# Reordering five attention queues of a fused attention and expert kernel on one Trainium2 core

**Trace summary.** One profiled execution on the slowest core, in us unless ns is written; L12 is line 12 of the kernel. 1 busy time (PEld: TensorE's weight loads), 2 busy tenths in 40 slices (PEclk: granted clock), 3 DMA queues, 4 the chain that ended last, 5 costly groups with the idle time before them and its releaser, 6 DMA issues.

```text
span 303.2 us, 11901 instructions
## 1 busy us (share of the span) xinstructions
PE 234.2 (77%) x4583; PEld 187.0 (62%) x4583; DVE 199.5 (66%) x716; ACT 173.6 (57%) x341; POOL 123.8 (41%) x147
## 2 busy tenths in 40 slices
PE   0955887876886886895895896656999989999980
PEld 0633455454554564564564664535899979999970
DVE  3984358686687578578579569568688954555550
ACT  3289295592583494485286285004376767777730
POOL 8858400400450360270270180072465773555561
PEclk9995699997998999899599599685599999999996
DMA  7993000000020020020020020012785745454400
GB/s 201 311 337 98 2 3 4 2 3 3 28 85 2 2 110 2 2 108 4 2 109 4 0 83 32 0 56 89 207 243 157 268 133 154 132 138 133 138 17 0
DMA packets 17460, 25.81 MB, mean 85 GB/s; under 512 B 2748, under 2 KB 13118, under 8 KB 17411
## 3 DMA queue, kind: packets, MB, share of 16 engines
q1 hardware_dynamic: 13616, 16.12, 18.7%
q0 software_dynamic: 3360, 8.73, 8.0%
q10 hardware_dynamic: 434, 0.27, 0.5%
HBM read 14.78 MB, written 10.78 MB: 84 GB/s over the span
## 4 chain that ended last, share of the span: by engine, by line
PE 56%; DVE 21%; issue 10%; ACT 4%; DMA 4%; POOL 2%; POOLq 1%; DVEq 0%; SPq 0%; ACTq 0%
PE bank L1163 9%; PE bank L1304 9%; PE bank L1313 8%; PE bank L1213 4%; DVE probs L733 4%; PE bank L1114 3%; DVE z_t L799 3%; PE bank L1120 2%; PE bank L1129 2%; PE bank L1147 2%; ACT h_t L479 2%; PE bank L1188 2%; PE bank L1116 2%; PE bank L1199 2%; PE bank L1108 2%
## 5 line engine op out<-in xcount | busy, mean ns | idle before, releaser
L389 POOL TENSOR_TENSOR guess<-var,minus_half 128x4 f32<-128x4 f32 x8 | 8.3, 1038 | 120.9 <-DVE var L646 120.9
L1163 PE MATMUL bank<-q_m,k_t 64*64 64x256 f32 x512 | 39.1, 424 | 21.8 <-DVE probs L733 15.3
L733 DVE TENSOR_TENSOR probs<-bank,causal 128x512 f32<-128x512 f32 x64 | 42.7, 687 | 20.0 <-PE bank L1163 19.8
L437 POOL DMA_INDIRECT out_dram<-q_m,slot_token x39 | 39.0, 1001 | 29.9 <-DVE q_m L1023 22.6
L1304 PE MATMUL bank<-q_m 128*128 128x128 f32 x312 | 43.1, 283 | 0.2 <-ACT q_m L581 0.2
L1313 PE MATMUL bank<-q_m,v_m 128*128 128x128 f32 x312 | 41.3, 276 | 0.0
L498 ACT ACTIVATE q_m<-q_t,slot_head 128x512 f32<-128x512 f32 x64 | 40.6, 709 | 0.2
L410 POOL DMA_INDIRECT sorted_rows<-row_buf,slot_i x32 | 34.8, 1087 | 13.5 <-issue 6.4
L1304 PEld LDWEIGHTS bank<-q_m 128*128 128x128 f32 x312 | 39.7, 199 | 0.6 <-issue 0.6
L1313 PEld LDWEIGHTS bank<-q_m,v_m 128*128 128x128 f32 x312 | 38.2, 193 | 0.0
L1163 PEld LDWEIGHTS bank<-q_m,k_t 64*64 64x64 f32 x512 | 18.2, 143 | 30.6 <-DVE probs L733 16.6
(11 more groups left out here) (205 smaller groups left out, 455.5 us busy)
## 6 DMA issues: line engine op xcount, KB each, us to landing
v_m<-sorted_rows SPq DMA_DIRECT2D x23, 196.0 KB, 2.4
x_all<-in_L_attn_x_dram SPq DMA_DIRECT2D x16, 128.0 KB, 4.3
w_all<-in_L_ffn_W_dram SPq DMA_DIRECT2D x1, 2048.0 KB, 10.0
probs<-sorted_rows SPq DMA_DIRECT2D x10, 196.0 KB, 3.3
sorted_rows<-zeros SPq DMA_DIRECT2D x8, 196.0 KB
q_m<-sorted_rows SPq DMA_DIRECT2D x6, 196.0 KB, 2.4
out_dram<-q_m,slot_token POOLq DMA_INDIRECT x39, 2.3
sorted_rows<-row_buf,slot_i POOLq DMA_INDIRECT x32
```

Of the source, the lines that this page charges most:

```text
L437: pool.indirect_dma_start(out_rows, bass.IndirectOffsetOnAxis(ap=slot_token[ring][:], axis=0), y_row[ring], None, bounds_check=B * T - 1, ...
L733: V.tensor_tensor(probs[:, s, b, part], score_bank[part][:].rearrange("p (n t) -> p n t", n=2), causal[:].rearrange("p a t -> p (a t)").un ...
L1163: last = mm(score_bank[part][L * half:L * half + L, 4 * L * n:4 * L * n + 4 * L], k_t[par][rows, tok:tok + L], q_m[par][rows, 4 * half:4 * ...
```

**Timings so far.**

- time, median of 3: 305.03 us (303.11 to 305.82)
- profiled execution: its own time, its span: 305.03 us, 303.2 us
- busy PE, DVE, ACT, POOL: 234.2 us (77%), 199.5 (66%), 173.6 (57%), 123.8 (41%)
- chain that ended last, by engine: PE 56%, DVE 21%, issue 10%, ACT 4%, DMA 4%, POOL 2%

**Task.**

```python
h = layernorm(x) * (1 + ca) + sa
q, k, v = split(h @ w_attn)                 # q, k = elu(q) + 1, elu(k) + 1
S_t = S_{t-1} + k_t v_t^T ; z_t = z_{t-1} + k_t
y_t = (q_t S_t) / (q_t . z_t + 1e-6)        # for each of 16 heads
x = x + ga * (y @ w_proj)
h = layernorm(x) * (1 + cb) + sb
e = argmax(h @ Wg + bg)
out = x + gb * (gelu(h @ W1[e]) @ W2[e])
```

**Patch.** The steps of the five queues are written out for all groups in one new order. The front of a group is now spread over two steps: norm and `h_t` of group g+2 belong to step g, the rest of group g+1 too. The state sums (`core_sums`) are separated from the across-chunk products. Logits, ranks and totals move from bank F0 to bank F2 (for all groups but the last). `v_n` and `k_n` hold 128 tokens in partitions, so values and turned keys take four matmuls each where there were sixteen, and the sums contract 64 rows and write 32 x 32. GpSimd applies scale and shift of the second norm to the rows, VectorE no longer does (except for the last group). VectorE's chain semaphore is replaced by one semaphore for each sequence of small operations, so that these can be interleaved with others.

```diff
-        k_n = [sb(f"k_n{n}", [P, CHUNKS, C]) for n in range(2)]
-        v_n = [sb(f"v_n{n}", [P, CHUNKS, L]) for n in range(2)]
+        k_n = [sb(f"k_n{n}", [P, GT, C]) for n in range(2)]
+        v_n = [sb(f"v_n{n}", [P, GT, C]) for n in range(2)]
...
# GpSimd
+            def route_norm(r):
+                row = row_buf[r % 2]
+                pool.wait_ge(norm2_ready, r + 1)
+                for t in range(GT):
+                    last = nc.gpsimd.tensor_scalar(row[:, t, 0:C], row[:, t, C:2 * C], mean2[:, t:t + 1],
+                                                   rstd2[:, t:t + 1], ALU.subtract, ALU.mult)
+                last.then_inc(plain_ready, 1)
+            def route_modulate(r, part):
+                h2 = row_buf[r % 2][:, :, 0:C].rearrange("p (b s) c -> p b s c", b=B)
+                pool.wait_ge([plain_ready, scaled][part], r + 1)
+                nc.gpsimd.tensor_tensor(h2, h2, mod_bc[:, :, 2 - part, :].unsqueeze(2).broadcast_to([P, B, 2, C]),
+                                        [ALU.mult, ALU.add][part]).then_inc([scaled, h2_ready][part], 1)
+            def step(g):
+                # placed: 2 <= g; route: 1 <= g < G
+                scatter(g-2, 0); root(g-1); scatter(g-2, 1); norm(g-1); modulate(g-1, 0); modulate(g-1, 1)
+                scatter(g-2, 2); scatter(g-2, 3)
# ScalarE, step(g)
+                relu_q, exp_q, relu_k, exp_k (g+1); masked_q(g+1, 0), (g+1, 1); front_v(g+1); masked_q(g+1, 2)
+                route_turned(g-1); masked_q(g+1, 3); front_kn(g+1); front_norm(g+2); front_ht(g+2); front_rden(g+1)
# VectorE, step(g)
+                spread(g-1, 1..2); probs(g, 0, 1, both); newton(g-1, 1); state(g, 1); newton(g-1, 2..4)
+                elu_q(g+1); probs(g, 1, 0, both); y(g, 0); elu_k(g+1); state(g, 2); probs(g, 1, 1, 0); y(g, 1)
+                state(g, 3); probs(g, 1, 1, 1); scan(g+1, 0..1); y(g, 2); qz(g+1); argmax(g-1, 1); state(g+1, 0)
+                argmax(g-1, 2); y(g, 3); argmax(g-1, 3..4); den(g+1, 0); argmax(g-1, 5); den(g+1, 1); argmax(g-1, 6)
+                core_rows(g); probs(g+1, 0, 0, both); slots(g-1, 1); x1(g); slots(g-1, 2); den(g+1, 2); slots(g-1, 3)
+                stats(g); slots(g-1, 4..7); spread(g, 0)
+            def core_rows(g):          # the wait and the row update that were in core_x1
+                dve.wait_ge(scattered[g % 2], 16 * GT * (g // 2) + 16 * (g % 2))
...
# TensorE
+            def front_v(f):
+                for t in range(GT):
+                    last = mm(F0[:, t * P:(t + 1) * P], h_t[:, t * P:(t + 1) * P], wqkv[:, 2 * C:3 * C],
+                              start=True, stop=True)
+            def front_kt(f):
+                for t in range(GT):
+                    last = nc.tensor.transpose(F1[:, t * P:(t + 1) * P], k_t[f % 2][:, t * P:(t + 1) * P], ident[:])
+            def step(g):
+                sums(g, 0); across(g, 0); q(g+1); k(g+1); scores(g, 1, 0); within(g, 0); sums(g, 1); across(g, 1)
+                v(g+1); scores(g, 1, 1); within(g, 1); sums(g, 2); across(g, 2); kt(g+1); sums(g, 3); across(g, 3)
+                turn(g-1); within(g, 2); within(g, 3); logits(g-1, F2); den(g+1); scores(g+1, 0, 0); proj(g)
+                rank(g-1, F2); scores(g+1, 0, 1); front_x(g+2); inv(g+1)
```

More of the change, by code:

```diff
@@ L407, in route_scatter @@
+            def route_scatter(r, t):
                 pool.wait_ge(gate_rows, 2)
                 pool.wait_ge(slots_ready, r + 1)
[L409 to L424, removed]
@@ L426, in _ @@
-            for r in range(G - 1):
-                route(r)
-            route_scatter(G - 2, 0, [0])
+                pool.indirect_dma_start(sorted_rows, bass.IndirectOffsetOnAxis(ap=slot_i[r % 2][:, t:t + 1], axis=0),
+                                        row_buf[r % 2][:, t, :], None).then_inc(scattered[r % 2], 16)
+            def step(g):
+                route = 1 <= g < G
+                placed = 2 <= g
+                if placed:
+                    route_scatter(g - 2, 0)
+                if route:
+                    route_root(g - 1)
+                if placed:
+                    route_scatter(g - 2, 1)
+                if route:
+                    route_norm(g - 1)
+                    route_modulate(g - 1, 0)
+                    route_modulate(g - 1, 1)
+                if placed:
+                    route_scatter(g - 2, 2)
+                    route_scatter(g - 2, 3)
@@ L429, in _ @@
+            for g in range(G):
+                step(g)
+            route_scatter(G - 2, 0)
             route_root(G - 1)
-            route_scatter(G - 2, 0, [1])
+            route_scatter(G - 2, 1)
             def rows_out(n, ring):
@@ L463, in front_norm @@
             def front_norm(f):
[L465 to L468, removed]
+                if f in (0, 2):
+                    act.wait_ge(norm_ready, 1 + f // 2)
+                wait_ge(act, xt_mm, f)
                 for t in range(GT):
                     n = GT * f + t
-                    last = nc.scalar.activation(xhat[:, t:t + 1, :], x_all[:, bass.ds(n, 1), :], ACT.Identity,
-                                                bias=shift[:, bass.ds(n, 1)], scale=rstd[:, bass.ds(n, 1)])
+                    last = nc.scalar.activation(xhat[:, t:t + 1, :], x_all[:, n:n + 1, :], ACT.Identity,
+                                                bias=shift[:, n:n + 1], scale=rstd[:, n:n + 1])
                 last.then_inc(xhat_ready, 1)
@@ L492, in front_exp, with masked_q @@
                 nc.scalar.activation(exp_k[:], relu_k[:], ACT.Exp, scale=-1.0).then_inc(ek_ready, 1)
-            def masked_q(f, par, slots):
+            def masked_q(f, part):
+                if f == 0:
+                    act.wait_ge(quad_ready, 1)
                 act.wait_ge(q_ready, f + 1)
[L497 to L501, removed]
-                act.wait_ge(v_mm, f + 1)
[L503 to L512, removed]
+                for a in range(2 * part, 2 * part + 2):
+                    last = nc.scalar.activation(q_m[f % 2][:, a, :], q_t[f % 2][:], ACT.Copy,
+                                                scale=slot_head[:, a:a + 1])
+                last.then_inc(qm_ready, 1)
@@ new lines, in front_v @@
+            def front_v(f):
+                if f == 0:
+                    act.wait_ge(masks, 5)
+                act.wait_ge(v_mm, f + 1)
+                nc.scalar.activation(v_n[f % 2][:], F0[:].rearrange("p (t c) -> p t c", t=GT), ACT.Copy)
+                for n in range(2):
+                    for half in range(2):
+                        for a in range(2):
+                            at = HD * (2 * half + a)
+                            last = nc.scalar.activation(
+                                v_m[f % 2][L * half:L * half + L, n:CHUNKS:2, a, :].rearrange(
+                                    "p t (q r) -> p t q r", q=QUADS)[:, :, :, at:at + HD],
+                                F0[L * n:L * n + L].rearrange("p (t q r) -> p t q r", t=GT, q=QUADS)[:, :, :, at:at + HD],
+                                ACT.Copy)
@@ L513, in front_v, with front_kn @@
                 last.then_inc(v_ready, 1)
-            def front_kn(f, par):
+            def front_kn(f):
                 act.wait_ge(kt_mm, f + 1)
[L517 to L522, removed]
@@ L530, in route_turned @@
                 nc.scalar.activation(h2_t[:], F0[:], ACT.Copy).then_inc(h2t_ready, 1)
-            def step(g, par, chain, front=True, norm=True, route=True):
-                f, fpar = g + 1, 1 - par
+            def step(g):
+                front = 0 <= g + 1 < G
+                ahead = 0 <= g + 2 < G
+                route = 1 <= g < G
                 if front:
[L535 to L538, removed]
+                    front_relu_q(g + 1)
+                    front_exp_q(g + 1)
+                    front_relu_k(g + 1)
+                    front_exp_k(g + 1)
+                    masked_q(g + 1, 0)
+                    masked_q(g + 1, 1)
+                    front_v(g + 1)
+                    masked_q(g + 1, 2)
                 if route:
@@ L541, in step @@
                 if front:
[L542 to L545, removed]
+                    masked_q(g + 1, 3)
+                    front_kn(g + 1)
+                if ahead:
+                    front_norm(g + 2)
+                    front_ht(g + 2)
                 if front:
-                    front_rden(f, fpar)
+                    front_rden(g + 1)
             act.wait_ge(var_ready, 1)
             nc.scalar.activation(root[:, HEAD], var[:, HEAD], ACT.Sqrt).then_inc(root_ready, 1)
[L551 to L570, removed]
+            for g in range(-2, G):
+                step(g)
             nc.scalar.activation(gelu_warm[:], c_col[:, 0:1], ACT.Gelu_apprx_tanh)
@@ L770, in route_stats @@
                 for t in range(GT):
-                    last = V.bn_stats(stats2[:, t, :], row_buf[par][:, t, C:2 * C])
-                if not isinstance(r, int) or r:
-                    dve.wait_ge(plain_ready, r)
-                chain.link(last)
```

(219 more changed lines are left out.)

432 lines of the change are left out of this document (210 added, 222 removed).

**Estimate beforehand.** The prediction took the attention stage to be bound by the queues' handover order: 1.1 + 1.4 + 1.0 = 3.5 us a step, 2.4 kept for overlap, 17 us over seven steps, 305.0 to 288 us; range 274 to 302 in 8 of 10 cases.

**Effect.** Run time went down by 8.3%.

The changed kernel takes 277.85 us (median of 12 runs, 276.87 to 279.62) where the kernel before took 305.01 us (median of 12, 300.93 to 308.57): ratio 0.917, 95% interval 0.913 to 0.920. The profiled executions span 275.1 and 303.2 us. Some executions of a kernel run in a slower state; ratios and their intervals compare the fast ones alone, medians count all.

A forecast was written before the change was run, and what follows sets the result against it.

The forecast's parts named there:

- What bounds the kernel: Attention stage: the order in which five queues hand work to each other, not one engine; a step of 23 us.
- The early h_t: End of step g: turned input of group g+2 made there, ready for the next step's projections; about 1.1 us a step.
- The modulation that left VectorE: Two modulations of a group leave VectorE, most of their time standing between scores and masking; 1.38 us a step.
- The slot chain behind the masking: VectorE no longer runs argmax and slots as one block before masking; a third of TensorE's idling, 1.0 us a step.
- The deduction for overlap: Sum of the three step terms: they overlap, so of 3.5 us a step only 2.4 are kept.
- The way to the other side: VectorE waits before masking for GpSimd's later scatters, each step losing 3.5 us there: 308 us; slower given 0.15.

**Why the prediction was right, and which terms were off.**

**The main cause.** The change took 27 us off (305.01 to 277.85) mainly because it opened one chain that closed every step. The slot chain of the routing is the row of small VectorE operations that turns ranks into slot numbers. Before, it stood between VectorE's first and second masking of the next group's scores, and the projected output stood behind the scores and inverses that waited for the second masking; x1 (input plus projected output), the next input and its projections followed. From the second masking to the next projection of q ran 7.46 us before and 3.53 us after, and the step went from 23.46 to 19.26 us. Two moves did it together: slots behind the maskings on VectorE, the projected output in front of the second scores on TensorE. In the changed kernel, with the slot chain put back between the maskings it took 285.6 us, with the projection put back behind the scores and inverses 287.3 us, and with both put back 312.5 us: 34.6 us, twice the 17.1 us of the two alone, with the old 7.48 us stretch back in the trace. By the six steps of the traces it is 7.9 and 4.4 us alone and 28.2 together. From the first of the two maskings, so that the slot chain is counted, the way to q took 10.1 us before, 7.2 with the slots put back, 6.5 with the projection put back, 9.7 with both and 4.1 in the changed kernel (medians of five steps).

This shows that in the new order both moves are needed. That the pair would be enough in the old order was not shown, and the projection moved alone there (logits and ranks in bank F2, loops written out) gave 298.2 us, 0.983 of before (0.976 to 0.991), where the loops written out alone gave 0.991 (0.985 to 0.998): nothing clear of the noise. There the slot chain, still in front of the second masking, waited 1.5 us a step for ranks that stood behind the projection. With both moves put back the changed kernel is also some 4% slower than the kernel before (ratio 1.042, 1.018 to 1.067), so the rest of the change costs time in that order; which part of it does was not tried.

Part of the gain came by way of TensorE's clock. In the stretch of 7.46 us the granted clock was 0.77, in that of 3.53 us 1.00. The kernel before with its loops written out, in the same old order, took 5.93 us for it in three steps at 1.00 and 7.2 to 7.5 us in two at 0.76 and 0.77. So about 1.5 of the 3.93 us are clock and 2.4 the order, an estimate from these stretches. Why the clock came back is not shown.

**What bounds the kernel** was predicted to be the order in which the queues hand work on, not an engine. Right for the kernel before: busy time fell by 1.4 us a step at most on any engine (GpSimd's rose by 3.9), the step by 4.2.

**The early h_t** (the next group's turned and modulated input, made at the end of the step before) was put at 1.1 us a step. Made at the step's start again in the changed kernel, the time was 280.8 us, so it is worth 3 us in all, about 0.4 a step. With the slot chain back in front of the second masking, undoing the early h_t as well cost nothing more (286.0 against 285.6 us). It was costed from its length in the old chain, without asking what else bound the step.

**The modulation that left VectorE** (scale and shift of the second norm), put at 1.4 us a step, is the term that failed. With it back on VectorE, behind the step's last masking, the changed kernel took 275.6 us, no slower than with it on GpSimd. At that place it stands ahead of no masking; its old place, ahead of one, was not tried. On GpSimd it has two prices: an operation takes 1401 ns on mean where VectorE took about 690, and VectorE's scans grow from 742 ns to as much as 1687 beside it. The Trainium skill, page "SBUF — State Buffer", section "Who interferes with whom", says that a VectorE instruction with two SBUF inputs contends with a GpSimd instruction that reads SBUF; the trace agrees, since the scan, which reads its operands from SBUF, took 910 to 1687 ns the ten times that it ran beside GpSimd's modulation and at most 740 elsewhere in the changed kernel, and is back at 744 ns with the modulation on VectorE.

**The slot chain behind the masking** was put at a third of TensorE's wait, 1.0 us a step. Undone alone it cost 7.7 us, 1.3 in each of six steps. It was sized nearly right for itself; its weight in the pair was not seen.

**The place of the projection** was not in the sum at all. Put back alone it cost 9.4 us (8.5 without the longest run), of which the trace has 4.4 in the six steps, mostly the first two, and 4.0 in the expert stage, which it does not touch; its weight is as the other half of the pair. The diff showed it: logits and ranks had shared bank F0 with the projected output, which therefore waited for the whole slot chain, and moving them to F2 let the output be made earlier.

**The deduction for overlap**, from 3.5 to 2.4 us a step, had no row behind it; the steps gave 4.2 (4.1 by the projections of q). That makes most of the 10 us by which the measured 277.85 lies below the predicted 288. The rest of the two spans' difference lies outside the steps: by the projections of q 1.1 us ahead of them, 1.7 between them and the first expert product, and 0.9 in the expert stage. That the total came out inside the range is in part luck: a term of 1.4 us gave nothing where it was tested, and the move that completes the pair, with the clock that came back, stood nowhere in the sum.

**The way to the other side** was that VectorE would wait in front of the masking for GpSimd's scatters, made later by the modulation, and lose 3.5 us a step. The wait did come, but at 4.2 us in four waits, about 1 us a step: on the chain that ended last the scatters land 3.0 to 4.4 us after their issue, but the steps leave room for most of it. It is on the chain that ended last of the changed kernel. No run took that wait away alone.

**Left open**: how much of the rest the new inner order and the layouts of v and k hold. By the trace the layouts are small on TensorE: turning k went from 1.08 to 0.59 us, the product for v from 1.08 to 1.09. Writing the loops out by itself was about 1% (ratio 0.991, 0.985 to 0.998).

**What to carry to other kernels.**

In a pipelined step, follow the chain once round, from a stage to the same stage of the next step, and ask which handovers close the loop. A move that opens it is worth little while another still closes it, so test moves in pairs before calling one of them worthless. Look for shared buffers that force an order (here one PSUM bank for ranks and output), and price an operation moved to another engine at that engine's measured rate, with what it does to its neighbour.

**What the runs showed of the hardware.**

VectorE's scan of 128 x 256 went from 742 to as much as 1687 ns beside a GpSimd operation with two operands from SBUF, while the masking, one of whose operands comes from PSUM, kept its 684 ns (687 before); the ten that ran beside GpSimd's modulation took 678 to 692. On GpSimd four normalizations of 128 x 128 with a mean and a factor for each row took 3.14 us, where two operations on 128 x 512 with broadcast operands took 2.1 in the kernel before.

The granted clock over the six steps was 0.91 before and 0.97 after. It did not follow the waits of TensorE alone: in the kernel before with its loops written out TensorE waited 2.0 to 2.4 us for the second masking in each of five steps, and the stretch behind it ran at 1.00 in three of them and at 0.76 and 0.77 in two. A step at 1.00 took 21.67 us there, one at 0.93 took 23.26. In the run with slot chain and projection both put back, TensorE waited 9.0 us in three such waits, and the scores behind them took 1.55, 1.99 and 1.09 us; 1.99 against 1.09 is near the ratio of the two levels, 2.4 and 1.2 GHz. A part of its 34.6 us is that.
